# A two-layer graph network: first-layer vector operands move to PSUM, second-layer gathers drop a wait

## The chip, the core and the metric

The kernel runs on one core of one Trainium2 chip. The metric is device microseconds (us) of one execution. Engines are named as in the profile: PE is TensorE (PEld its weight loads), DVE is VectorE, ACT is ScalarE, POOL is GpSimd, SP is SyncE.

## The reference

There are 12500 nodes with 64 features and 400000 edges, sorted by target. Each layer adds to the node rows the result of a message pass:

```python
h = relu(layernorm(x))
# layer 0: per edge, then summed over the edges of a target
e   = silu(layernorm(concat(h[src], edge_attr_32) @ W1 + b1))
agg = segment_sum(silu(e @ W2 + b2), dst)
x   = x + layernorm(silu(concat(agg, h) @ Wu + bu))
h = relu(layernorm(x))
# layer 1: plain sum of source rows, then a two-layer perceptron per node
agg = segment_sum(h[src], dst)
x   = x + relu((h + agg) @ M1 + c1) @ M2 + c2
```

## The kernel before

All engines run hand-written programs that meet only in semaphores. Edges are cut into 391 blocks of 1024 (8 columns of 128). Row tables lie in HBM; the rows of a block's sources come by 8 indirect DMAs (one a column, 128 rows of 256 bytes), which POOL issues into one of the slots of `gat` (L725).

**First layer** (all 391 blocks, written out without a loop; a step is one block, and each engine does different stages of several blocks in a step). The stages of block n, with their lines:

- POOL gathers into slot n mod 4, after block n-4's slot was read (`g_z`).
- PE multiplies the edge features into one of two PSUM banks (L738).
- DVE adds gathered rows and product, "z" (L1018, `z_ready`); this frees the slot.
- ACT squares (L959), DVE sums squares for four blocks (L1000) and makes 1/sqrt of the variance in 12 short steps (L274 to L283, tile `st`).
- DVE multiplies z by it (L1041, `normalised`); PE transposes (L745); ACT applies Silu (L973, "hidden").
- PE second product (L751), ACT Silu (L761), PE transposes back (L756), ACT copies (L765).
- DVE writes the block's one-hot of target offsets in its window of 40 nodes (L777, `one_hot`, operands `winf` and `rel_all`).
- PE sums over the window: 8 matmuls into one of two PSUM banks `ag[0]`, `ag[1]` (L770, `window_sums`). DVE adds the two halves into the column tile `cT` (L810, L814; semaphore `g_add`).

In one step j, PE does window sums of block j-14, edge product of block j+1, then the transposes and second product of older blocks. DVE does z of block j, normalising of j-6, one-hot of j-12, adding of j-15. PSUM has 8 banks, two each for `zp`, `tp`, `mp`, `ag`.

**Second layer** (36 rounds in a hardware loop; a round has 2 tiles of 128 nodes and 3 gathered blocks). Most edges are not gathered: a matrix of counts is built per tile and multiplied with all node rows. Per tile there are 16 chunks: DVE makes one-hots of keys for two chunks (L1684, L1686), PE multiplies pairs of them (L1628, 4 matmuls a chunk, semaphore `d_use`), ACT copies the counts out (L1577), and PE then multiplies the tile before with the rows (L1607, 7 matmuls a chunk). Between them, PE sums each gathered block once a round (L770, at chunks 8, 19 and 29 of the round's 32; semaphore `k_sum`). Of the 3 slots of `gat`, slot j is gathered again after three waits: for the indices of the next block, which ACT converts (L790, `k_idx`, at chunks 10, 21 and 31, itself after `k_sum`); for `k_sum`; and, column by column c, for `d_use` to reach chunk `SUMMED[j] + 2 + 4*c//3` of the round before, so that the 8 columns are spread over some 9 chunks.

Of the kernel before, what the change touches and what calls it, by code (L numbers as in the profile page):

```python
# [16 lines left out]
def build_gnn(nc, x, src, dst, src_rows, dst_rows, dst_heads, head_cols, edge_quads, W1, b1, g1, be1, W2, b2, Wu, bu, gn, bn, M1, c1, M2, c2, out):  # L17
    f32, bf16, i32, i16 = mybir.dt.float32, mybir.dt.bfloat16, mybir.dt.int32, mybir.dt.int16
    ALU = mybir.AluOpType
# [43 lines left out]
    with ctx:  # L63
# [202 lines left out]
        HALF = 6  # L266
        RSTD = 12

        def rstd_step(v, k, total, y, t):

            if k == 0:
                return v.tensor_scalar(total, total, 1.0 / F, EPS, ALU.mult, ALU.add)  # L274
            if k == 1:
                return v.tensor_scalar(t.bitcast(i32), total.bitcast(i32), 1, None, ALU.logical_shift_right)
            if k == 2:
                return v.tensor_scalar(y.bitcast(i32), t.bitcast(i32), -1.0, float(0x5F3759DF), ALU.mult, ALU.add)
            if k % 3 == 0:
                return v.scalar_tensor_tensor(t, y, -0.5, y, ALU.mult, ALU.mult)  # L280
            if k % 3 == 1:
                return v.tensor_tensor(t, t, total, ALU.mult)
            return v.scalar_tensor_tensor(y, t, 1.5, y, ALU.add, ALU.mult)  # L283

        def rstd(v, total, y, t, step, base):

# [485 lines left out]
                               start=(k == 0), stop=(k == PAIRS - 1))  # L772
            return mm

        def one_hot(v, j, rel):

            return v.tensor_tensor(oh[:, j, :, :], per_tile(winf[:, :], BC), bcast(rel, WIN), ALU.is_equal)  # L777

        def block_of(t, n):

# [82 lines left out]
        g_sum = sem("l0_window_summed")  # L863
        g_even = sem("l0_even_sums_added")
        g_add = sem("l0_sums_added")

# [13 lines left out]
        with nc.Block() as block:  # L882
# [25 lines left out]
            @block.tensor  # L908
            def _(pe):
                def edges(e, j):  # L910

                    s, n = lagged(e, j, 0)
                    if there(n):

                        wait(pe, g_ea[s], rows_before(e, j) * 16 + 16)
                        wait(pe, g_z, n + 1 - 2)
                        edge_products(pe, s, zp[j % 2]).then_inc(g_ep, 1)

                def step(e, j):
                    s, n = lagged(e, j, WSUM)  # L920
                    if there(n):

                        wait(pe, g_msg, n + 1)
                        wait(pe, g_oh, n + 1)
                        wait(pe, g_add, n + 1 - 2)
                        window_sums(pe, s, msg[:, s, :, :], ag[(j - WSUM) % 2]).then_inc(g_sum, 1)
                    edges(e, j + EARLY)
                    s, n = lagged(e, j, TURN)
                    if there(n):

                        wait(pe, g_n, n + 1)
                        wait(pe, g_h, n + 1 - 2)
                        transposes(pe, s, tp[(j - TURN) % 2]).then_inc(g_t, 1)
                    s, n = lagged(e, j, BACK)
                    if there(n):

                        wait(pe, g_mt, n + 1)
                        wait(pe, g_msg, n)
                        back_transposes(pe, (j - BACK) % 2).then_inc(g_bt, 1)
                    s, n = lagged(e, j, SECOND)  # L940
                    if there(n):

                        wait(pe, g_h, n + 1)
                        wait(pe, g_mt, n)
                        second_products(pe, s).then_inc(g_m, 1)
                with pe.If(flagged(pe) == 0):
                    for j in range(EARLY):
                        edges(0, j)
                    rounds(step, WSUM)
# [43 lines left out]
            def _(v):  # L993
# [9 lines left out]
                def chain(e, j, k):  # L1003

                    _, q = whole_round(e, j, 1)
                    if in_rounds(q):
                        wait(v, g_ra if k else g_red, q * RSTD + k if k else q + 1)
                        rstd_step(v, k, st[:, 0, :], st[:, 1, :], st[:, 2, :]).then_inc(g_ra, 1)

                def z_ready(e, j):  # L1010

# [10 lines left out]
                def sums_added(e, j):  # L1022

                    s, n = lagged(e, j, WADD)
                    if there(n):
                        wait(v, g_sum, n + 1)
                        wait(v, g_add, n)
                        of = ag[(j - WADD) % 2]
                        to = window_of(v, n)
                        add_even(v, to, of).then_inc(g_even, 1)  # L1030
                        wait(v, g_even, n + 1)
                        add_odd(v, to, of).then_inc(g_add, 1)

                def normalised(e, j):

                    s, n = lagged(e, j, NORMED)
                    if there(n):
                        if s == 0:
                            wait(v, g_ra, (rows_before(e, j - NORMED) + 1) * RSTD)
                        wait(v, g_t, n + 1 - UN)  # L1040
                        v.tensor_tensor(zn[:, s, 0:BC, :], zb[:, (j - NORMED) // UN % 2, s, :, :],  # L1041
                                        bcast(st[:, 1, s * BC:(s + 1) * BC], F), ALU.mult).then_inc(g_n, 1)

                def hots(e, j):

                    s, n = lagged(e, j, HOT)
                    if there(n):
                        wait(v, g_sum, n + 1 - UN)
                        one_hot(v, s, block_of(rel_all, n)).then_inc(g_oh, 1)

                def step(e, j):
                    s = j % UN
# [19 lines left out]
                    else:  # L1072
                        hots(e, j)
                        sums_added(e, j)
                with v.If(flagged(v) == 0):
                    rounds(step, WADD)

        def general(layer, table):
# [431 lines left out]
        HOTS = ({6: 1}, {4: 2, 7: 3})  # L1510
        ADDS = ({1: -1, 6: 0}, {3: 1})
        TURN_AT, ADD_AT = 4, 5
        SUMMED = (8, CHS + 3, CHS + 13)

        def two(body):

# [18 lines left out]
        with nc.Block() as block:  # L1535
            @block.gpsimd
            def _(pool):
                def step(r, j):
# [2 lines left out]

                    wait(pool, k_sum, n - GN + 1)
                    wait_alone(pool, "gpsimd")
                    for c in range(BC):

                        wait(pool, d_use, (r - 1) * (2 * CHS) + SUMMED[j] + 2 + 4 * c // 3)
                        wait_alone(pool, "gpsimd")
                        gather_column(pool, htab, 0, j, c, g_gat[j])

                def both(r):  # L1550
                    for j in range(GN):
# [313 lines left out]
```

## Time and profile before

| what | us |
|---|---|
| median of 3 runs | 6866.53 (6833.98 to 6909.95) |
| the profiled execution, its own time | 6848.77 |
| its span in the profile | 6847.0 |
| first layer's gathers (3128) | from 198.7 to 4803.6 |
| second layer's gathers (864) | from 5043.4 to 6707.4 |
| busy over the span: POOL, PE, DVE, ACT | 4179.8, 3626.0, 2512.6, 2062.5 |

Busy shares are averages over two layers with different limits, so each layer is to be read from its own stretch. What ended a wait is inferred from semaphores; "remote" means that nothing the profile records ended just before, and "issue" that the engine waited for nothing it shows. The ends of matmuls are modelled.

### The profile page before, as it was taken

How to read it: one execution, taken by the hardware profiler on the slowest of the kernel's cores; microseconds unless marked ns; L12 is line 12 of the kernel's file. 1: busy time of each engine (PE TensorE's matmuls, PEld its weight loads, DVE VectorE, ACT ScalarE, POOL GpSimd, SP SyncE). 2: the span in 40 equal slices, each digit the busy share in tenths (PEclk: the TensorE clock that was granted, in tenths of full speed). 3: DMA queues.
4: the chain of work that ended last, by engine and by line, in shares of the span. 5: the costliest groups of instructions: out<-in, count | busy, mean ns of one | idle time of the engine just before them, and what ended most of it. 6: DMA issues, size and time to landing. Idle time of an engine off the chain costs nothing. (4 is left out here: it accounts for less than half of the span.)

```text
span 6847.0 us, 74878 instructions
## 1 busy us (share of the span) xinstructions
PE 3626.0 (53%) x23503; PEld 2878.6 (42%) x23503; DVE 2512.6 (37%) x5224; ACT 2062.5 (30%) x2933; POOL 4179.8 (61%) x4140
## 2 busy tenths in 40 slices
PE   6334434444434343443444444434658887788887
PEld 5223323323323222232333332223547777777775
DVE  6222222222222222222222222222666565565663
ACT  2012212212212212122121222212345555555554
POOL 3766666666666666666666666666355555556551
PEclk9566666666666666666666666666669999998999
DMA  3111111111111111111111111111110000000001
GB/s 91 40 31 35 34 33 34 35 33 34 34 33 35 33 33 35 33 34 34 34 34 33 34 34 33 33 34 34 33 35 17 17 17 17 17 16 17 17 17 41
DMA packets 266211, 216.80 MB, mean 32 GB/s; under 512 B 148754, under 2 KB 199186, under 8 KB 265490
## 3 DMA queue, kind: packets, MB, share of 16 engines
q0 software_dynamic: 130048, 133.43, 10.3%
q1 hardware_dynamic: 135954, 80.85, 4.2%
q8 instruction: 98, 1.61, 0.1%
q14 instruction: 111, 0.91, 0.0%
HBM read 199.59 MB, written 14.40 MB: 31 GB/s over the span
## 5 line engine op out<-in xcount | busy, mean ns | idle before, releaser
L725 POOL DMA_INDIRECT gat<-layer_rows,idx x3992 | 3999.8, 1002 | 2287.1 <-issue 1212.0
L1018 DVE TENSOR_TENSOR edge_buffers<-ps,gat 128x512 f32<-128x512 f32 x391 | 270.5, 692 | 3291.8 <-remote 2629.2
L756 PE MATMUL ps<-ident,node_buffers 128*128 128x128 f32 x1564 | 311.2, 334 | 1930.5 <-issue 1251.1
L1577 ACT ACTIVATE node_buffers<-ps 125x800 bf16<-125x800 f32 x1152 | 948.3, 838 | 718.5 <-PE ps L1628 574.8
L756 PEld LDWEIGHTS ps<-ident,node_buffers 128*128 128x128 f32 x1564 | 221.2, 171 | 2015.9 <-issue 2015.7
L973 ACT ACTIVATE edge_buffers<-ps,gcol 128x512 f32<-128x512 f32 x391 | 304.5, 779 | 2523.9 <-remote 1740.3
L1628 PE MATMUL ps<-node_buffers 128*128 128x200 bf16 x4608 | 650.2, 266 | 335.5 <-ACT node_buffers L1577 175.5
L1607 PE MATMUL ps<-edge_buffers,node_buffers 125*128 125x192 bf16 x7200 | 814.9, 257 | 5.2 <-issue 5.2
L751 PE MATMUL ps<-edge_buffers,w2d 128*128 128x512 f32 x782 | 560.1, 807 | 340.0 <-ACT node_buffers L761 262.6
L1607 PEld LDWEIGHTS ps<-edge_buffers,node_buffers 125*128 125x128 bf16 x7200 | 708.7, 142 | 18.5 <-issue 16.8
L770 PEld LDWEIGHTS ps<-one_hots,edge_buffers 128*128 128x128 f32 x3128 | 541.9, 246 | 308.1 <-issue 288.2
L1684 DVE TENSOR_TENSOR node_buffers<-iol,node_buffers 128x1024 bf16<-128x1024 bf16 x576 | 398.3, 691 | 649.4 <-PE ps L1628 502.2
L1628 PEld LDWEIGHTS ps<-node_buffers 128*128 128x128 bf16 x4608 | 415.8, 102 | 420.6 <-issue 267.0
L738 PE MATMUL ps<-w1e,edge_buffers 128*128 128x256 f32 x1564 | 510.8, 449 | 138.9 <-issue 80.7
L1686 DVE TENSOR_TENSOR node_buffers<-ioh,node_buffers 128x1600 bf16<-128x1600 bf16 x576 | 568.2, 986 | 0.0
L770 PE MATMUL ps<-one_hots,edge_buffers 128*128 128x80 f32 x3128 | 522.7, 325 | 14.5 <-DVE cT L814 9.6
L745 PE MATMUL ps<-ident,node_buffers 128*128 128x128 f32 x1564 | 303.5, 295 | 292.1 <-issue 290.6
L765 ACT ACTIVATE edge_buffers<-ps 128x512 f32<-128x512 f32 x391 | 232.4, 594 | 695.2 <-remote 607.3
L738 PEld LDWEIGHTS ps<-w1e,edge_buffers 128*128 128x128 f32 x1564 | 324.5, 231 | 162.0 <-issue 126.4
L761 ACT ACTIVATE node_buffers<-ps,b2col 128x512 f32<-128x512 f32 x391 | 269.7, 690 | 399.6 <-remote 297.6
L745 PEld LDWEIGHTS ps<-ident,node_buffers 128*128 128x128 f32 x1564 | 214.3, 151 | 387.7 <-issue 355.3
L751 PEld LDWEIGHTS ps<-edge_buffers,w2d 128*128 128x128 f32 x782 | 153.3, 245 | 379.4 <-issue 378.2
(186 smaller groups left out, 3013.3 us busy)
## 6 DMA issues: line engine op xcount, KB each, us to landing
gat<-layer_rows,idx POOLq DMA_INDIRECT x3992
edge_buffers<-in_edge_quads SPq DMA_DIRECT2D x391, 128.0 KB
node_buffers<-in_x SPq DMA_DIRECT2D x5, 625.0 KB
layer_rows<-node_buffers SPq DMA_DIRECT2D x25, 125.0 KB
residual_rows<-node_buffers SPq DMA_DIRECT2D x5, 625.0 KB
layer_rows<-node_buffers SPq DMA_DIRECT2D x5, 625.0 KB
node_buffers<-residual_rows SPq DMA_DIRECT2D x5, 625.0 KB
out<-node_buffers SPq DMA_DIRECT2D x25, 125.0 KB
```

Source lines behind the costliest of these rows:

```text
L725: pool.indirect_dma_start(out=gat[:, j, c, :], out_offset=None, in_=table[:, :], in_offset=bass.IndirectOffsetOnAxis(ap=idx[:, half, j, c: ...
L738: mm = pe.matmul(o[:, k * 4 * F:(k + 1) * 4 * F], ea[:, j, k, :], w1e[:, :], start=True, stop=True)
L745: mm = pe.transpose(o[:, k * 128:(k + 1) * 128], zn[:, j, 2 * k:2 * k + 2, :].rearrange("p c f -> p (c f)"), ident[:, :])
L751: return pe.matmul(mp[0][:, 0:PAIRS * 128], w2d[:, :], hT[:, j, :], start=True, stop=True)
L756: mm = pe.transpose(mp[1][:, k * 128:(k + 1) * 128], msgT[:, half, k * 128:(k + 1) * 128], ident[:, :])
L770: mm = pe.matmul(to[:, 0:2 * WIN], rows_of[:, 2 * k:2 * k + 2, :].rearrange("p c f -> p (c f)"), oh[:, j, 2 * k:2 * k + 2, :].rearrange("p ...
L973: a.activation(hT[:, s, :], tp[(j - HID) % 2][:, 0:PAIRS * 128], ACT.Silu, bias=gcol[:, 1:2], scale=gcol[:, 0:1]).then_inc(g_h, 1)
L1577: a.activation(cnt[0:TP, s, ch * 8 * T:(ch + 1) * 8 * T].rearrange("p (b k) -> p b k", b=2), built[ch % 2][0:TP, :, :], ACT.Copy).then_inc ...
L1607: mm = pe.matmul(wide, cnt[0:TP, s, t:t + (GW - 1) * T + 1:T], hparts[:, t, :, :].rearrange("p k f -> p (k f)"), start=(t == 0), stop=(t = ...
L1628: mm = pe.matmul(built[ch % 2][:, i // 2, (i % 2) * 2 * T:(i % 2 + 1) * 2 * T], ohl[:, ch // 2 % 2, k // 2, :, k % 2], ohk[:, ch // 2 % 2, ...
L1684: v.tensor_tensor(ohl[:, g % 2, :, :, :], iol[:, :, :].unsqueeze(1).broadcast_to([128, GP // 2, 128, 2]), spread(keyl, d, g, 128), ALU.is_ ...
L1686: v.tensor_tensor(ohk[:, g % 2, :, :, :], ioh[:, :, :].unsqueeze(1).broadcast_to([128, GP // 2, 2 * T, 2]), spread(keyh, d, g, 2 * T), ALU ...
```

## The change

Three things. In the first layer, DVE's one-hot and its normalising multiply each read one operand from PSUM in place of SBUF: the numbers 0 to 39 (copied there once) and the inverse deviation (the last of the 12 steps writes it there). The bank for them is the second window-sum bank, so all window sums now go to `ag[0]`, and PE's sums of a block wait until DVE has added those of the block before (`g_add`, n in place of n-1). In the second layer, the per-column waits for `d_use` are gone: `gather` issues the 8 columns after `k_idx` and `k_sum`. No instruction changes its place in the order of its engine.

```diff
-        def rstd_step(v, k, total, y, t):
+        def rstd_step(v, k, total, y, t, result=None):
...
-            return v.scalar_tensor_tensor(y, t, 1.5, y, ALU.add, ALU.mult)
+            return v.scalar_tensor_tensor(y if result is None or k + 1 < RSTD else result, t, 1.5, y, ALU.add, ALU.mult)
...
-        def one_hot(v, j, rel):
+        numbers = ps[:, 7, 0:WIN]
+        inverse = ps[:, 7, 64:64 + UN * BC]
+
+        def one_hot(v, j, rel, of=None):
...
-            return v.tensor_tensor(oh[:, j, :, :], per_tile(winf[:, :], BC), bcast(rel, WIN), ALU.is_equal)
+            return v.tensor_tensor(oh[:, j, :, :], per_tile(winf[:, :] if of is None else of, BC), bcast(rel, WIN), ALU.is_equal)
...
-                        wait(pe, g_add, n + 1 - 2)
-                        window_sums(pe, s, msg[:, s, :, :], ag[(j - WSUM) % 2]).then_inc(g_sum, 1)
+                        wait(pe, g_add, n)
+                        window_sums(pe, s, msg[:, s, :, :], ag[0]).then_inc(g_sum, 1)
...
-                        rstd_step(v, k, st[:, 0, :], st[:, 1, :], st[:, 2, :]).then_inc(g_ra, 1)
+                        rstd_step(v, k, st[:, 0, :], st[:, 1, :], st[:, 2, :], inverse).then_inc(g_ra, 1)
...
-                        of = ag[(j - WADD) % 2]
                         to = window_of(v, n)
-                        add_even(v, to, of).then_inc(g_even, 1)
+                        add_even(v, to, ag[0]).then_inc(g_even, 1)
                         wait(v, g_even, n + 1)
-                        add_odd(v, to, of).then_inc(g_add, 1)
+                        add_odd(v, to, ag[0]).then_inc(g_add, 1)
...
-                                        bcast(st[:, 1, s * BC:(s + 1) * BC], F), ALU.mult).then_inc(g_n, 1)
+                                        bcast(inverse[:, s * BC:(s + 1) * BC], F), ALU.mult).then_inc(g_n, 1)
...
-                        one_hot(v, s, block_of(rel_all, n)).then_inc(g_oh, 1)
+                        wait(v, g_num, 1)
+                        one_hot(v, s, block_of(rel_all, n), numbers).then_inc(g_oh, 1)
...
+                    v.tensor_copy(numbers, winf[:, :]).then_inc(g_num, 1)
                     rounds(step, WADD)
...
                     wait(pool, k_sum, n - GN + 1)
                     wait_alone(pool, "gpsimd")
-                    for c in range(BC):
-
-                        wait(pool, d_use, (r - 1) * (2 * CHS) + SUMMED[j] + 2 + 4 * c // 3)
-                        wait_alone(pool, "gpsimd")
-                        gather_column(pool, htab, 0, j, c, g_gat[j])
+                    gather(pool, htab, 0, j, g_gat[j])
```

## Rows read from the trace of the kernel before

**Rows 1.** By stretch: busy us (x) of PE, PEld, DVE, ACT, POOL; TensorE clock, DMA, GB/s.

```profile
2000.00:3000.00 1000.00, 414.83 (x1870) 299.92 (x1868) 264.95 (x707) 204.17 (x296) 657.43 (x680) 0.66 0.16 34
...
5400.00:6000.00 600.00, 482.70 (x4670) 444.40 (x4668) 360.48 (x551) 345.02 (x476) 341.05 (x309) 0.92 0.09 17
```

**Rows 2.** Gathers of 1000 to 4600, by line, then durations min/median/max.

```profile
L725 POOL DMA_INDIRECT gat<-layer_rows,idx x2435 | 2359.1, 969 | 1241.1 <-issue 744.0 <-DVE edge_buffers L1018 448.9 <-ACT idx L801 48.2
...
L725 POOL DMA_INDIRECT gat<-layer_rows,idx x2435: 941/947/1460, 1000.2 to 4599.0; - x188
```

**Rows 3.** DVE's groups by line, 1000 to 4600.

```profile
L1018 DVE TENSOR_TENSOR edge_buffers<-ps,gat 128x512 f32<-128x512 f32 x303 | 209.6, 692 | 2552.9 <-remote 2117.2 <-PE ps L738 320.2 <-issue 112.3
L1041 DVE TENSOR_TENSOR node_buffers<-edge_buffers,st 128x512 f32<-128x512 f32 x303 | 207.7, 686 | 2.8 <-issue 0.2
...
L777 DVE TENSOR_TENSOR one_hots<-winf,rel_all 128x320 f32<-128x320 bf16 x303 | 147.0, 485 | 0.0
```

**Rows 4.** Timeline, first layer: start, duration, instruction, idle before it and releaser.

```profile
2002.25 0.99 POOL L725 DMA_INDIRECT gat<-layer_rows,idx  x1 [5.66 <-DVE edge_buffers L1018]
...
2004.58 0.69 DVE L1041 TENSOR_TENSOR node_buffers<-edge_buffers,st 128x512 f32<-128x512 f32 x1
...
2004.80 1.30 POOL L725 DMA_INDIRECT gat<-layer_rows,idx  x1 [0.30 <-issue]
...
2007.72 0.94 POOL L725 DMA_INDIRECT gat<-layer_rows,idx  x1 [0.30 <-issue]
...
2008.15 0.69 DVE L1018 TENSOR_TENSOR edge_buffers<-ps,gat 128x512 f32<-128x512 f32 x1 [0.82 <-PE ps L738]
...
2008.97 1.29 POOL L725 DMA_INDIRECT gat<-layer_rows,idx  x1 [0.31 <-issue]
...
2009.35 0.48 DVE L777 TENSOR_TENSOR one_hots<-winf,rel_all 128x320 f32<-128x320 bf16 x1
```

**Rows 5.** Timeline of POOL: gathers behind a long wait, and one last gather ahead.

```profile
1966.57 1.04 POOL L725 DMA_INDIRECT gat<-layer_rows,idx  x1 [6.42 <-DVE edge_buffers L1018]
...
1995.64 0.95 POOL L725 DMA_INDIRECT gat<-layer_rows,idx  x1 [0.30 <-issue]
...
2049.39 0.99 POOL L725 DMA_INDIRECT gat<-layer_rows,idx  x1 [6.20 <-DVE edge_buffers L1018]
...
2109.05 1.03 POOL L725 DMA_INDIRECT gat<-layer_rows,idx  x1 [7.36 <-DVE edge_buffers L1018]
```

**Rows 6.** Timeline around one such wait: edge product, z, window sums, window add.

```profile
1976.48 1.07 PE L738 MATMUL ps<-w1e,edge_buffers 128*128 128x256 f32 x4
...
2000.77 0.69 DVE L1018 TENSOR_TENSOR edge_buffers<-ps,gat 128x512 f32<-128x512 f32 x1 [16.06 <-remote]
...
2001.21 1.83 PE L770 MATMUL ps<-one_hots,edge_buffers 128*128 128x80 f32 x8
...
2003.80 0.20 DVE L814 TENSOR_TENSOR cT<-cT,ps 64x40 f32 x1
```

**Rows 7.** Timeline, second layer: index conversion, first gather of a burst, a wait within.

```profile
5598.96 0.20 ACT L790 ACTIVATE idx<-src_all 128x8 int32 x1
5600.17 0.98 POOL L725 DMA_INDIRECT gat<-layer_rows,idx  x1 [5.10 <-PE ps L1628]
...
5609.87 1.24 POOL L725 DMA_INDIRECT gat<-layer_rows,idx  x1 [1.76 <-PE ps L1628]
```

**Rows 8.** Count copies of ACT by stretch (busy, count), then three from the timeline.

```profile
5074.00:5090.00 16.00, 6.03 (x8) 1.00 0.12 24
...
5400.00:6000.00 600.00, 338.46 (x412) 0.92 0.09 17
...
5646.45 2.74 ACT L1577 ACTIVATE node_buffers<-ps 125x800 bf16<-125x800 f32 x3
```

**Rows 9.** Gathers in the first of those stretches; window sums in the second layer.

```profile
5074.00:5090.00 16.00, 12.64 (x12) 1.00 0.12 24
...
L770 PE MATMUL ps<-one_hots,gat 128*128 128x80 f32 x720 | 121.1, 325 | 0.0
```

More of the change, by code:

```diff
@@ L865, in build_gnn @@
         g_add = sem("l0_sums_added")
+        g_num = sem("l0_numbers_ready")
         NORMED, TURN, HID, SECOND, FEAT, BACK, MSG, HOT, WSUM, WADD = 6, 8, 9, 10, 11, 12, 13, 12, 14, 15
@@ L1512, in build_gnn @@
         TURN_AT, ADD_AT = 4, 5
-        SUMMED = (8, CHS + 3, CHS + 13)
         def two(body):
```

## The prediction, made before the changed kernel ran

> **What bounds the kernel now.** I read the stretches first, since the busy shares of the whole span mix two layers. In the first layer POOL is the busiest engine, 657 of 1000 us, and PE is busy 415; in the second PE leads with 483 of 600 us, POOL 341 [rows 1]. So the first layer is read from POOL's waits, the second from PE's pace.
>
> First layer: the gathers by line show 2435 of them in 2359.1 us busy and 1241.1 idle, 3600.2 together or 1.478 us a gather, 11.83 us a block of 8 [rows 2]. The least that POOL needs is 0.947 (median) plus the 0.30 between two gathers, 1.25 us, 10.0 a block. What lies between has two parts: gathers that last longer than the median, and long waits for DVE's z (L1018), which frees a slot [rows 2, 5].
>
> The waits come in a rhythm. POOL restarts at 1966.57, 2002.25, 2049.39 and 2109.05, after waits of 6.42, 5.66, 6.20 and 7.36 us [rows 4, 5]; between them I count 24, 32 and 40 gathers, thus 3, 4 and 5 blocks in 35.68, 47.14 and 59.66 us: 11.89, 11.79 and 11.93 us a block. The timeline around the second says why it waits. PE's edge product is recorded from 1976.48 for 1.07 us, but the z that needs nothing else still missing starts only at 2000.77, some 23 us later, and 5 us after POOL's last gather began at 1995.64 [rows 5, 6]. While gathers stream, PE's results are signalled late; when POOL runs out of slots and stops, they come through, several z's follow each other, and POOL restarts. I don't know what delays the signals; the rows only show that it goes with unbroken gathers. So POOL plus a stop of some 6 us is the bound of the first layer, and the number of z's that get through around a stop sets the length of a run.
>
> Second layer: ACT's count copies give the pace of the chunks, 412 in 600 us or 1.456 us each; undisturbed, three take 2.74 us, 0.91 each [rows 8]. Gathers slow PE here too.
>
> **The change part by part.** *PSUM operands of DVE.* A gather is longer where it meets the one-hot or the normalising multiply: 1.30 us beside L1041, 1.29 beside L777 and L1041, but 0.94 beside L1018, which has one operand in PSUM already [rows 4]. Moving an operand of both should take all gathers to the median: 969 less 947 is 22 ns, times 3128 gathers, 69 us, all on POOL's path. The Trainium skill (SBUF — State Buffer, section "SBUF: two separate sides") has this as a lock: a vector operation with two SBUF inputs and GpSimd shut each other out of a shared port pair for a whole instruction. By that rule, were each of these operations met by a gather, a block would hold POOL up by both durations, estimated 1.17 us, 458 us in all; the trace agrees in which operations hurt, not in how much, since few meet a gather at its critical part.
>
> Does the PSUM operand cost DVE time? L1018 takes 692 ns with it, L1041 686 without, both 512 elements [rows 3]: 6 ns on each of two operations in 391 blocks, 5 us, and for the one-hot the same per element: its 485 ns for 320 elements against 686 for 512 is a slope of 1.05 ns, so bf16 from SBUF gains it nothing now. DVE idles 2552.9 of 3600 us before L1018, which hides it; at the worst it is 5 us. The one copy of the numbers is a single small operation. The Trainium skill (VectorE: DVE Perf Modes, section "Why PSUM operands drop a tier") says that a PSUM operand costs a vector operation its faster modes, which would speak against the change; the slope in the row shows no such mode in use, so by it the sum stays.
>
> *One bank for window sums.* PE's sums of a block now wait for DVE's add of the block before, and behind that wait stand PE's edge product of the next block, its transposes and second products; z of the next block waits for that edge product. At the restart shown the sums began at 2001.21 and the add ended at 2004.00 [rows 6]: 2.8 us later. Between 2000.77 and 2008.15 three z's started [rows 4, 6], 3.7 us a step. With the wait a step is DVE's z, normalising, one-hot and adds (0.69, 0.69, 0.49 and about 0.4), then the sums (1.0 to 1.83) and edge product (1.07): 4.4 to 5.2 us. So two, at times three, z's get through where three did. While signals are late the wait should cost nothing, as they come through in order anyway. I expect runs of four and five blocks to become runs of three and four. The price is small, because a shorter run has a shorter wait: the run of three cost 11.89 us a block, and its 24 gathers took 30.02 us, so it held hardly any of the collisions that go. If all runs become like it, the first layer changes by 11.89 less 11.83, times 391: plus 24 us. If the mix stays, minus 69. Nothing tells which end is nearer, as one block fewer is what I expect of most but not all; I take the middle, minus 23 us.
>
> *Second layer.* The waits that go are not what starts a burst. ACT converts the indices at 5598.96 to 5599.16, and the first gather starts at 5600.17 [rows 7]; the profile lists PE's pairs as the releaser, but the pairs up to chunk 21 that this burst asks for were done, and the conversion sits behind chunk 21's copy on ACT. That wait stays. What goes is the wait inside a burst, 1.76 us at 5609.87 [rows 7]. The gathers then land earlier, for which nobody waits: window sums sit idle for 0.0 us in this layer [rows 9]. What is late next is PE's pace. Early in the layer, where POOL was behind and no such wait held it, 8 copies took 16 us, 2.0 us a chunk, while 12 gathers ran, 1.33 us each [rows 8, 9]. A round of 24 such gathers takes 32 us and lets 16 chunks pass; the other 16 at 0.91 take 14.6; 46.6 in all, against 32 times 1.456, 46.6 now. So zero. With free chunks at 1.0 us it is plus 1.4 us in 35 rounds, plus 49; below zero I see 20 at most, from instructions that POOL drops.
>
> Sum: minus 23 and zero, so the profiled execution's 6848.8 us becomes 6826. It stands 17.8 us under the median of the runs, so I predict 6844 us.
>
> **The rivals.** *The collisions go and runs don't shorten.* For: PE's signals come in order and late, so PE's running ahead may be worth nothing. Then minus 69; if runs of four become the rule, 40.0 plus 6.20 is 11.55 us a block, minus 110. That is 6757 to 6798. Against: the 2.8 us in the row.
>
> *The new wait turns into the bound (slower).* Place: PE's window sums after each restart. It decides if only one z gets through before signals turn late, besides the one that comes late: runs of two blocks, 16 gathers in 20.0 plus a wait of 5.66, 12.83 us a block. If they alternate with runs of three, five blocks take 61.3 us, 12.27 a block, 0.44 more, plus 172: 7038. For: a step of 5.2 us against some 7.4 us of window. Against: the second z needs one step only.
>
> *Unbroken bursts cost the second layer (slower).* The wait inside a burst is a breath for PE. If each of 105 bursts loses it, up to 1.76 us is lost each, 185 us; half of that, with the forecast's minus 23, gives 6936. For: PE's late signals in the first layer grow with the length of a run. Against: the balance of 46.6 us above. The Trainium skill (SBUF — State Buffer, same section) says that PE never waits on another engine for SBUF, and that DMA and compute don't slow each other; by it this rival would be nil, but 2.0 against 0.91 us a chunk says that gathers do slow PE's work somehow.
>
> *It does nothing in the second layer, and in the first gains and losses cancel*: that lies within the forecast.
>
> **How the numbers follow.** A measurement of this kernel can tell about 1% from no change. The forecast, within 1% of 6866.5, has 0.46 (its own range 6798 to 6890); the gain without shorter runs 0.26; the new wait as bound 0.15; the costly bursts 0.13, of which a part stays under 1%. So faster 0.26, same 0.47, slower 0.27. The range runs from 6755, the far end of the gain, to 6985, beyond the costly bursts and short of the worst of the new wait.
>
> **What would show it.** In the profile after: first-layer gathers at a mean of 947 to 950 ns; POOL's waits for z more in number, near 5.7 us each; window sums (L770's heirs) waiting for DVE's second add; second-layer bursts without a wait inside, starting as now a microsecond after ACT's index conversion; and some 412 count copies in 600 us. I'd be wrong if the first layer's gathers were over by 4750 or only after 4900, or if the copies fell under 400 in 600 us.

## The result, and the profile after

The changed kernel takes 6913.93 us (median of 32 runs, 6888.59 to 6985.93) against 6870.65 for the kernel before on the same chip: a ratio of 1.0066, 95% interval 1.0046 to 1.0086. It is slower by 0.5 to 0.9 per cent. On a second chip the ratio was 1.0088 (1.0053 to 1.0123). The forecast was a little faster, so its sign was wrong.

The profiled execution has a span of 6931.0 us against 6847.0. From first to last gather the first layer takes 4658.0 us (200.8 to 4858.9) where it took 4604.9: 53 us more. Between the layers lie 251.6 us, 12 more, and the second layer's gathers take 1680.2 us, 16 more. The other 3 us of the 84 lie at the two ends.

First the two stretches of [rows 1], with the same columns:

```profile
2000.00:3000.00 1000.00, 452.73 (x1826) 336.13 (x1826) 256.79 (x689) 201.26 (x289) 631.06 (x668) 0.66 0.15 33
5400.00:6000.00 600.00, 492.65 (x4823) 451.47 (x4822) 372.84 (x570) 352.92 (x489) 382.13 (x320) 0.93 0.09 17
```

POOL issues fewer gathers in 1000 us of the first layer (668 for 680) and is busy for less. Now the groups by line of 1000 to 4600, which answer to [rows 2, 3]: gathers, z, normalising, one-hot.

```profile
L725 POOL DMA_INDIRECT gat<-layer_rows,idx x2411 | 2280.4, 946 | 1321.4 <-issue 831.3 <-DVE edge_buffers L1022 477.0 <-ACT idx L804 13.2
...
L1022 DVE TENSOR_TENSOR edge_buffers<-ps,gat 128x512 f32<-128x512 f32 x302 | 209.0, 692 | 2564.8 <-remote 2049.2 <-PE ps L738 316.5 <-issue 198.2
L1044 DVE TENSOR_TENSOR node_buffers<-edge_buffers,ps 128x512 f32<-128x512 f32 x302 | 205.2, 680 | 2.6
...
L780 DVE TENSOR_TENSOR one_hots<-ps,rel_all 128x320 f32<-128x320 f32 x302 | 146.1, 484 | 0.2 <-issue 0.2
```

A gather lasts 946 ns where it lasted 969, just as forecast, and the operations on PSUM operands cost DVE nothing (680 and 484 ns for 686 and 485). But POOL's idle time went from 1241.1 us for 2435 gathers to 1321.4 for 2411, from 510 to 548 ns a gather. It gives back the 23 ns and 15 more: 1.494 us a gather in all, 1.479 before.

The idle time shows in POOL's timeline, gathers behind a long wait (compare [rows 5]):

```profile
1912.93 0.95 POOL L725 DMA_INDIRECT gat<-layer_rows,idx  x1 [4.58 <-issue]
1948.57 0.94 POOL L725 DMA_INDIRECT gat<-layer_rows,idx  x1 [5.93 <-DVE edge_buffers L1022]
1984.25 0.95 POOL L725 DMA_INDIRECT gat<-layer_rows,idx  x1 [5.25 <-DVE edge_buffers L1022]
2008.49 0.95 POOL L725 DMA_INDIRECT gat<-layer_rows,idx  x1 [4.52 <-issue]
2044.21 0.95 POOL L725 DMA_INDIRECT gat<-layer_rows,idx  x1 [5.32 <-DVE edge_buffers L1022]
```

From restart to restart there are now 35.7, 35.7, 24.2 and 35.7 us: runs of three, three, two and three blocks. Over the whole layer I count 82 runs of three blocks, 56 of two and 3 of four; before, 55 of four, 29 of three and 12 of five. On average a stop lasted 5.3 us after three blocks, 6.3 after four and 7.7 after five in the trace before, and lasts 4.1 after two and 5.5 after three now. So the runs shortened more than forecast, and there are 143 stops of over 3 us in place of 101.

PE's waits of 1000 to 4600 (engine, line, waited for: total, times, longest) show the new wait at the window sums, where before 5.3 us stood:

```profile
PE ps L770 <- DVE cT L817: 527.9, 89, 14.0
```

And the step round a restart, as z, add, sums and edge product have it (compare [rows 6]):

```profile
1947.10 0.69 DVE L1022 TENSOR_TENSOR edge_buffers<-ps,gat 128x512 f32<-128x512 f32 x1 [13.91 <-remote]
...
1948.91 0.20 DVE L817 TENSOR_TENSOR cT<-cT,ps 64x40 f32 x1
...
1950.23 1.83 PE L770 MATMUL ps<-one_hots,edge_buffers 128*128 128x80 f32 x8
...
1951.86 1.17 PE L738 MATMUL ps<-w1e,edge_buffers 128*128 128x256 f32 x4
...
1953.06 0.69 DVE L1022 TENSOR_TENSOR edge_buffers<-ps,gat 128x512 f32<-128x512 f32 x1 [3.95 <-PE ps L738]
```

The second z comes 5.96 us after the first; before, the three z's behind the stop at 2000 came 4.5 and 2.8 us apart (2000.77, 2005.31, 2008.15). The sums stand behind the add, the edge product behind the sums, z behind the edge product.

### The profile page after: what moved, and what is told of

Same layout as the page of the kernel before. It is cut to its first block and busy times, and to the rows that moved or that the text cites. A ratio compares the mean times of both kernels' runs of the same rounds, so it can differ in the third digit from the quotient of the medians.

```text
span 6931.0 us, 73562 instructions
## 1 busy us (share of the span) xinstructions
PE 3853.0 (56%) x23503; PEld 3069.9 (44%) x23503; DVE 2500.6 (36%) x5225; ACT 2071.0 (30%) x2933; POOL 4144.1 (60%) x4140
## 5 line engine op out<-in xcount | busy, mean ns | idle before, releaser
L770 PE MATMUL ps<-one_hots,edge_buffers 128*128 128x80 f32 x3128 | 622.8, 365 | 1684.6 <-DVE cT L817 617.6
L770 PEld LDWEIGHTS ps<-one_hots,edge_buffers 128*128 128x128 f32 x3128 | 574.9, 273 | 2050.4 <-issue 1581.0
L738 PE MATMUL ps<-w1e,edge_buffers 128*128 128x256 f32 x1564 | 645.6, 556 | 87.4 <-DVE edge_buffers L1022 59.3
L756 PE MATMUL ps<-ident,node_buffers 128*128 128x128 f32 x1564 | 316.9, 340 | 617.3 <-ACT edge_buffers L765 330.4
L751 PE MATMUL ps<-edge_buffers,w2d 128*128 128x512 f32 x782 | 517.1, 749 | 174.4 <-ACT node_buffers L761 162.1
L756 PEld LDWEIGHTS ps<-ident,node_buffers 128*128 128x128 f32 x1564 | 244.6, 180 | 646.2 <-issue 645.9
L738 PEld LDWEIGHTS ps<-w1e,edge_buffers 128*128 128x128 f32 x1564 | 399.5, 281 | 149.1 <-issue 92.7
L745 PE MATMUL ps<-ident,node_buffers 128*128 128x128 f32 x1564 | 329.2, 350 | 0.0
L745 PEld LDWEIGHTS ps<-ident,node_buffers 128*128 128x128 f32 x1564 | 280.4, 191 | 82.4 <-issue 46.4
L1044 DVE TENSOR_TENSOR node_buffers<-edge_buffers,ps 128x512 f32<-128x512 f32 x391 | 265.6, 680 | 3.5
```

The lines of the kernel that those rows point to most:

```text
L738: mm = pe.matmul(o[:, k * 4 * F:(k + 1) * 4 * F], ea[:, j, k, :], w1e[:, :], start=True, stop=True)
L745: mm = pe.transpose(o[:, k * 128:(k + 1) * 128], zn[:, j, 2 * k:2 * k + 2, :].rearrange("p c f -> p (c f)"), ident[:, :])
L751: return pe.matmul(mp[0][:, 0:PAIRS * 128], w2d[:, :], hT[:, j, :], start=True, stop=True)
L756: mm = pe.transpose(mp[1][:, k * 128:(k + 1) * 128], msgT[:, half, k * 128:(k + 1) * 128], ident[:, :])
L770: mm = pe.matmul(to[:, 0:2 * WIN], rows_of[:, 2 * k:2 * k + 2, :].rearrange("p c f -> p (c f)"), oh[:, j, 2 * k:2 * k + 2, :].rearrange("p ...
```

## The experiments

Seventeen kernels beside the change ran, in five groups, each on a chip of its own; the kernel before ran along each time (6733 to 6868 us, by chip), so ratios are to be compared, not times. Its trace is that of the first chip throughout. In the expectations, theory W says that the wait for the one bank costs the time of the first layer, B that unbroken bursts cost the second layer; S and Q are explained where they appear, and L, which names two different rivals, O and P in the expectation itself.

### The change taken apart

**The second layer alone.** Before, with the burst of 8 gathers without waits between them:

```
-                    for c in range(BC):
-                        wait(pool, d_use, (r - 1) * (2 * CHS) + SUMMED[j] + 2 + 4 * c // 3)
-                        wait_alone(pool, "gpsimd")
-                        gather_column(pool, htab, 0, j, c, g_gat[j])
+                    gather(pool, htab, 0, j, g_gat[j])
```

> The kernel before with only the second layer's edit (no wait for the pair products inside a burst). Theory W (the first layer's wait for the adds costs more than its operands give): 0 to +15 us against before, ratio 1.000 to 1.002, and in the profile the first layer's gathers as before (mean 969 ns). Rival B (unbroken bursts slow the second layer): +40 to +70 us, ratio 1.006 to 1.010.

Ratio 1.0047 (1.0023 to 1.0072): 32 us, between the two theories. Its gathers of the second layer take 1620.5 us; in the next two kernels, which keep the old waits, 1573.0 and 1571.8 on the same chip. The pace of the count copies on ACT (5200 to 6400, the rows of this kernel, then of the one-bank kernel below):

```profile
L1573 ACT ACTIVATE node_buffers<-ps 125x800 bf16<-125x800 f32 x841 | 691.8, 838 | 496.2 <-PE ps L1624 422.9 <-remote 51.5 <-issue 2.4
```

```profile
L1577 ACT ACTIVATE node_buffers<-ps 125x800 bf16<-125x800 f32 x875 | 721.1, 838 | 467.3 <-PE ps L1628 390.5 <-remote 42.0 <-issue 12.5
```

841 copies in 1200 us against 875: 1.427 us a chunk against 1.371, with more waiting for PE. So bursts without a breath do slow PE here, by a third to a half of what that rival had priced in the prediction.

**The first layer alone.** The change without its last piece, so that the second layer keeps its old waits:

```
+                    for c in range(BC):
+                        wait(pool, d_use, (r - 1) * (2 * CHS) + SUMMED[j] + 2 + 4 * c // 3)
...
-                    gather(pool, htab, 0, j, g_gat[j])
```

> The changed kernel with the second layer's per-column waits put back: the first layer's edits alone. Theory W: +30 to +55 us against before, ratio 1.004 to 1.008; runs of POOL of two and three blocks. Rival B: 0 or below, ratio 0.990 to 1.000.

Ratio 1.0126 (1.0081 to 1.0170), more than expected.

**One bank alone.** Before, with the window sums of all blocks in one bank; operands stay in SBUF:

```
-                        wait(pe, g_add, n + 1 - 2)
-                        window_sums(pe, s, msg[:, s, :, :], ag[(j - WSUM) % 2]).then_inc(g_sum, 1)
+                        wait(pe, g_add, n)
+                        window_sums(pe, s, msg[:, s, :, :], ag[0]).then_inc(g_sum, 1)
-                        of = ag[(j - WADD) % 2]
+                        of = ag[0]
```

> The kernel before with one bank for the window sums and the wait for the adds of the block before; the vector operands stay in SBUF, the second layer stays as before. Theory W: the wait by itself costs +110 to +130 us (ratio 1.016 to 1.019), gathers still 969 ns. Rival O (reading PSUM is what costs the vector engine, the wait is free): ratio 1.000.

Ratio 1.0092 (1.0058 to 1.0125), half of the price that W expected. From first to last gather the first layer takes 4551.8 us where it is untouched (the second-layer kernel above), 4602.9 with one bank, 4614.7 with one bank and PSUM operands. The wait alone thus costs 51 us, and PSUM operands, which the sum had put at minus 69, bring nothing or a little loss. POOL's gathers in 1000 to 4600, one bank alone and then the whole first layer of the change:

```profile
L725 POOL DMA_INDIRECT gat<-layer_rows,idx x2440 | 2353.3, 964 | 1248.0 <-issue 775.2 <-DVE edge_buffers L1018 440.8 <-ACT idx L801 32.0
```

```profile
L725 POOL DMA_INDIRECT gat<-layer_rows,idx x2435 | 2297.4, 943 | 1303.0 <-issue 788.9 <-DVE edge_buffers L1022 508.3 <-ACT idx L804 5.8
```

Each gather is 21 ns shorter (943 for 964), the idle time is 24 ns a gather longer. The runs show where it goes. Untouched, 77 of this chip's 97 stops come after four blocks; with one bank 116 of 124 come after three. Runs of two (28 of 131) appear only with the shorter gathers on top. The wait itself, in the one-bank kernel (PE's waits):

```profile
PE ps L770 <- DVE cT L814: 736.8, 100, 21.0
```

**The sums a step later.** The change, with one-hot and window sums moved from lags 12 and 14 to 13 and 15, to give the add more time:

```
-        NORMED, TURN, HID, SECOND, FEAT, BACK, MSG, HOT, WSUM, WADD = 6, 8, 9, 10, 11, 12, 13, 12, 14, 15
+        NORMED, TURN, HID, SECOND, FEAT, BACK, MSG, HOT, WSUM, WADD = 6, 8, 9, 10, 11, 12, 13, 13, 15, 15
```

> The changed kernel with TensorE's window sums one step later (WSUM 15 in place of 14, and the one-hot 13 in place of 12), so that the edge product of the next block no longer stands behind the wait for the newest add. Theory W: the wait's cost goes, the 69 us of the shorter gathers stay: -70 to -40 us against before, ratio 0.990 to 0.994. Rival L (one bank is too few wherever the sums stand; the wait moves to the vector engine's adds): +30 to +50 us, ratio 1.004 to 1.008.

Ratio 1.0305 (1.0270 to 1.0339). I had taken this as a mend; it is by far the worst of the four. Sums and adds now stand in the same step, so DVE's adds wait for sums that PE starts in that step. The trace shows what that does: the late signals are now waited for at the add (DVE's waits of 1000 to 4600), while z waits only 308.0 us for such signals.

```profile
DVE cT L813 <- remote: 1839.5, 132, 29.3
```

The first layer takes 4718.0 us, 103 more than the first layer of the change. The second layer's gathers take 1640.8 us, a second kernel with bursts on this chip against the 1573.0 and 1571.8 without.

**The change again**, on the chip of the next three:

> The change as it is, on one chip with the next three. Its halves measured apart gave 1.0126 (first layer) and 1.0047 (second layer). If the halves add up: 1.014 to 1.020. If the 1.0066 of the first comparison holds on every chip: 1.004 to 1.009, and then the halves overlap or the chips differ.

1.0088 (1.0053 to 1.0123), which fits the first comparison and not the sum of the two halves, 1.017. On its chip the second layer's gathers took 1653.0 us, and 1621.9, 1639.1 and 1663.4 in three kernels with the old waits, so there the bursts cost no more than these differ. The halves were measured on another chip, whose untouched kernel is 116 us quicker; the whole change did not run there, so whether chips or the sum differ stays open.

### Does POOL's time count?

In theory S, POOL's gathers and stops of some fixed length add up, which is what the prediction's first term took for granted. In theory Q, POOL runs ahead of something that takes some 1.4 us for each gather, and the stops only make up for it.

**A mark beside each gather.** Before, with a small memset ahead of each first-layer gather (and one wait a block, on the memset of the block before):

```
+                        for c in range(BC):
+                            mark = pool.memset(dst_n[:, c:c + 1], 0)
+                            gather_column(pool, ptab, j // UN, s, c, g_gat[s])
+                        mark.then_inc(g_mark, 1)
```

> Before, with one small memset of 128x1 int32 (0.10 us in the set-up of this program) ahead of each of the 3128 gathers of the first layer, and one wait more a block. Theory S (POOL's time and its stops add up, so what a gather gains or loses is gained or lost in the end): at least 3128 times 0.10, 313 us, a ratio of 1.045 or more. Rival P (POOL's stop ends when PE's late signals come, whatever POOL did before, so time on POOL only shortens the stop): under 1.015, with stops shorter than the 6.3 us of before. In between, the share of 313 us that shows is the share of a gather's time that counts; then the 69 us that the PSUM operands take off are worth that share.

1.0016 (0.9994 to 1.0039). This told nothing: the memset fits into the 0.305 us that lie between two gathers anyway, and gathers still start 1.25 us apart.

**Three slots ahead:**

```
-        AHEAD = 4
+        AHEAD = 3
```

> Before, with gathers let only 3 blocks ahead of z, not 4. Nothing else is changed. Theory W (each run of POOL ends in a stop of some 5.5 to 6.3 us, so what counts is how many blocks a run holds): runs lose one block each, 3.8 to 2.8 on average, 10.0 + 6.0/2.8 = 12.1 us a block against 11.8, some 120 us: 1.012 to 1.022. Rival L (signals are late for as long as gathers stream, so a shorter run stops as often as its slots run out but the stop is shorter): stops of 4 to 5 us and within 0.7 per cent. If it is faster, fewer gathers in flight help PE.

0.9995 (0.9957 to 1.0032), with runs of four and three blocks and stops of 6.5 and 5.3 us as before. So the number of slots does not set the length of a run. I had expected a loss.

**Half of the gathers.** Only the even columns are gathered from the fifth block on, so half of the rows in z are old ones (the counts that z waits for are halved too):

```
-                        gather(pool, ptab, j // UN, s, g_gat[s])
+                        for c in range(0, BC, 1 if n < UN else 2):
+                            gather_column(pool, ptab, j // UN, s, c, g_gat[s])
```

> Before, with only the even four of the eight columns of a block gathered in the first layer (from the fifth block on), so half of the rows in z are stale; nothing else is changed. If gathers that stream are what holds up PE's signals: PE's edge products and z's follow each other in a step of 3.7 to 5.2 us throughout, POOL needs 5.0 us a block, and the first layer falls from 4605 us to 2000 to 2600. If PE's signals are late for another reason, the stops of 6 us stay and a block takes 5.0 plus 6.0/3.8, 6.6 us or more, 2600 us and over.

0.6856 (0.6826 to 0.6886). The first layer falls to 2460 us, in the range of the first reading. The 1548 gathers left out save 2132 us against the 4591.8 of the kernel with three slots, 1.38 us each, more than the 1.25 that POOL needs for one. For each of the 1580 gathers left, though, it takes 1.56 us, so not all of the time goes by gathers. The stops of over 3 us are shorter: 3.6 and 3.8 us after 12 and 16 gathers, as 48 of the 77 are. The 4.1, 5.3, 6.3 and 7.7 us after 16, 24, 32 and 40 gathers of the change and of before lie near a line with a slope of 0.15 us a gather, from which theory Q comes: 1.25 plus 0.15.

**Gathers spaced, and a pause once a block.** Two small memsets ahead of each gather, or eight ahead of each block, each with the same one wait a block:

```
+                        for c in range(BC):
+                            pool.memset(dst_n[:, c:c + 1], 0)
+                            mark = pool.memset(reln[:, c:c + 1], 0)
+                            gather_column(pool, ptab, j // UN, s, c, g_gat[s])
```

```
+                        for c in range(BC):
+                            mark = pool.memset(dst_n[:, c:c + 1], 0)
+                        mark.then_inc(g_mark, 1)
                         gather(pool, ptab, j // UN, s, g_gat[s])
```

> Before, with two small memsets (0.117 us each in the run with one) ahead of each gather of the first layer. One memset fitted into the 0.305 us between two gathers (0.19 us besides it), so it tested nothing of POOL's time; two make the gap 0.42 us, gathers 1.37 us from start to start instead of 1.25. Theory Q (the stops make up for POOL running ahead of something that takes some 1.40 us a gather: stops were 4.1, 5.3, 6.3 and 7.7 us after 16, 24, 32 and 40 gathers, and 3.7 after 16 when half of the gathers were left out, a slope of 0.15 us a gather): a ratio of 0.985 to 1.006, stops of 1.5 to 4 us. Theory S (POOL's time and stops of a fixed length add up): plus 3128 times 0.12, 375 us, ratio 1.045 or more, stops of 5 to 6.5 us.

> Before, with eight such memsets ahead of the first gather of each block and none between its gathers: a pause of some 0.8 us more a block, gathers otherwise 1.25 us apart. Theory Q: like the spaced gathers, 0.985 to 1.006, stops shorter by about 0.8 us for each block of a run. Theory S: 391 times 0.8, 313 us, 1.04 or more.

0.9962 (0.9930 to 0.9994) and 1.0050 (1.0022 to 1.0078). Both fall to Q's side, but again they were no test of POOL's time: memsets can start 0.03 us apart, so two still fit between most gathers (2626 of 3127 gaps stay at 0.3 us), and eight take 0.35 us. The two memsets did change the stops: 70 of over 3 us, and 212 pauses of 1 to 2 us, where the trace before has 101 and 11. z still waits for late signals, 2229.8 us of 1000 to 4600.

**One bank, and the first layer of the change, each with the two memsets** (the edits above put together):

> The one-bank wait alone, with two memsets ahead of each gather as in the first of these runs. If the wait costs time because PE has only the short while around a stop in which its signals are punctual (window theory), and spaced gathers make signals punctual, the ratio to the first of these runs is 1.000 to 1.004. If the wait costs by itself or the spacing doesn't help PE, it stays at 1.006 to 1.012 over it.

> The first layer of the change (one bank and PSUM operands; the second layer as before), with two memsets ahead of each gather. By theory Q the shorter gathers are worth nothing here too: within 0.4 per cent of the run before this one. If POOL's time counts, 69 us, 1 per cent, below it.

1.0115 (1.0071 to 1.0158) and 1.0124 (1.0082 to 1.0167). Since nothing was really spaced, the first says only that the wait costs 1.5 per cent over the run with two memsets, above both expectations. The second repeats what one bank showed: PSUM operands bring nothing (943.5 against 960.8 ns a gather over the layer, and 0.1 per cent more time).

**Gathers spaced wider.** A memset that does not fit, 128x270, each behind the one before it:

```
+        held = sb("held", [128, 270])
...
-                        gather(pool, ptab, j // UN, s, g_gat[s])
+                        for c in range(BC):
+                            wait(pool, g_mark, n * BC + c)
+                            pool.memset(held[:, :], 0.0).then_inc(g_mark, 1)
+                            gather_column(pool, ptab, j // UN, s, c, g_gat[s])
```

> Before, with a memset of 128x270 float32 (0.27 us by the 0.62 of 625 elements in the set-up) ahead of each gather of the first layer, behind the memset before it; two small memsets still fitted into the 0.305 us between gathers, this one should make it 0.43 to 0.48, 0.12 to 0.17 us a gather on POOL's path. Theory S (POOL's time counts): plus 375 to 530 us, a ratio of 1.05 to 1.08. Theory Q (POOL only runs ahead of something that needs some 1.40 us a gather, and the stops make up for it): 0.99 to 1.01, and the stops at one length of run shorter by 0.12 to 0.17 us times the gathers of the run, 2 to 4 us.

0.9932 (0.9897 to 0.9968): with some 0.2 us more of POOL's time for each of 3128 gathers, 630 us in all, the kernel is faster by 0.3 to 1.0 per cent. Theory S is out. POOL's timeline, and its groups and its only wait in 1000 to 4600:

```profile
2000.06 0.34 POOL L908 MEMSET held<- 128x270 f32 x1
2000.56 0.95 POOL L726 DMA_INDIRECT gat<-layer_rows,idx  x1 [0.17 <-issue]
2001.51 0.34 POOL L908 MEMSET held<- 128x270 f32 x1
2002.01 0.95 POOL L726 DMA_INDIRECT gat<-layer_rows,idx  x1 [0.16 <-issue]
```

```profile
L726 POOL DMA_INDIRECT gat<-layer_rows,idx x2476 | 2355.3, 951 | 407.4 <-issue 407.4
L908 POOL MEMSET held<- 128x270 f32 x2475 | 842.0, 340 | 1.5
```

```profile
POOL gat L726 <- issue: 407.4, 2476, 0.2
```

Gathers start 1.453 us apart, and POOL never stops: not one gap over 0.6 us in the layer, where there were 101 stops of over 3 us. In the same time it issues 2476 gathers, where before it issued 2435; most of that may be the chip, as the untouched first layer issues 2469 on the other quick one (the second-layer kernel), and takes 4551.8 us where this one takes 4548.9. The gain itself stands on the ratio alone, taken on one chip. And z no longer waits for late signals; DVE's waits in the same stretch, of before (which answers to the z row of [rows 3]) and of this kernel:

```profile
DVE edge_buffers L1018 <- remote: 2117.2, 123, 32.1
```

```profile
DVE edge_buffers L1023 <- DMA gat<-layer_rows,idx: 2030.3, 233, 10.0
```

"Remote", with waits up to 32.1 us, was the mark of a signal that came long after PE's record: in all 123 of these waits the last of z's semaphores to rise was that of the edge product. It is gone from z. PE now runs ahead, and z waits for the rows it adds.

**Spaced closer.** The same with 128x200:

```
-        held = sb("held", [128, 270])
+        held = sb("held", [128, 200])
```

> Before, with a memset of 128x200 float32 ahead of each gather of the first layer instead of 128x270: 0.28 us instead of 0.34, so 1.39 us from start to start instead of 1.453. If signals stay punctual, the first layer is 3128 times 1.39, 4350 us, 200 us under the 4549 of the wider spacing: a ratio of 0.960 to 0.970 to before. If what lies behind needs 1.40 us a gather or more, stops return: 0.975 to 1.000.

0.9880 (0.9827 to 0.9934). The memset takes 281 ns and gathers start 1.395 us apart, but there are 38 stops of over 3 us again, the first after 24 blocks and the others after 7 to 17, and the layer takes 4557 us, 1.457 a gather, where the wider spacing took 4549 and 1.454. So if Q's something is a time for each gather, it takes some 1.45 to 1.46 us, a little more than the slope said. The line doesn't hold here: but for the first, these stops last 3.5 to 4.2 us, however long the run. Its rows for 1000 to 4600 show the late signals back as well:

```profile
DVE edge_buffers L1023 <- remote: 1688.5, 134, 29.1
```

### Where does the one-bank wait cost?

**Sums last in PE's step**, with one bank and, as its control, with two. The block of window sums moves behind the second products:

```
-                        wait(pe, g_msg, n + 1)
-                        wait(pe, g_oh, n + 1)
-                        wait(pe, g_add, n)
-                        window_sums(pe, s, msg[:, s, :, :], ag[0]).then_inc(g_sum, 1)
                     edges(e, j + EARLY)
...
                         second_products(pe, s).then_inc(g_m, 1)
+                        wait(pe, g_msg, n + 1)
+                        wait(pe, g_oh, n + 1)
+                        wait(pe, g_add, n)
+                        window_sums(pe, s, msg[:, s, :, :], ag[0]).then_inc(g_sum, 1)
```

> The one-bank wait alone, with the window sums at the end of PE's step instead of its start, so that the next edge product, transposes and second products don't stand behind the wait. If the price (1.0092 in the run of the wait alone) is what stands behind it on PE: 0.998 to 1.004. If it is the adds' place on DVE: 1.006 to 1.012, as before.

> Before, two banks, with the window sums at the end of PE's step. Control of the second of these runs: 0.996 to 1.004 if the place of the sums alone does nothing; under 0.996 if the edge product, now ahead of the sums, brings z forward by the sums' 1.0 us and lets another block through near a stop.

1.0205 (1.0140 to 1.0271) and 1.0089 (1.0054 to 1.0124). Both miss. Moving the sums costs 0.9 per cent by itself, and the wait costs 1.2 per cent over that, though PE's wait for the add falls from 736.8 us to 233.2:

```profile
PE ps L770 <- DVE cT L814: 233.2, 33, 17.3
```

What makes the price is not shown by this. In PE's order the next step's edge product still stands behind the sums, only a step later. And in both kernels, as in the one with the sums a step later, DVE's add now waits for the late signals, 1808.0 and 1870.3 us. Stops after four blocks were 7.9 and 6.5 us.

**Adds early on DVE.** One bank, with both adds right behind z:

```
                         z_ready(e, j)
+                        sums_added(e, j)
                         normalised(e, j)
...
                         hots(e, j)
-                        sums_added(e, j)
```

> The one-bank wait alone, with DVE's two adds right behind z, ahead of the normalising multiply and the one-hot, so that the bank comes free 1.2 us earlier in a step. If the price is the longer step (window theory: 3.7 us a step without the wait, 4.3 with it, so fewer steps near a stop): 0.998 to 1.004. If DVE now waits for the sums ahead of its other work and a step is as long again: 1.006 to 1.02.

1.0051 (1.0017 to 1.0085), against 1.0092 for one bank alone: nearer to the mend than to no effect, with overlapping intervals on two chips. PE's wait falls from 736.8 us to 157.8, and runs of six and seven blocks appear, 11 of 91:

```profile
PE ps L770 <- DVE cT L814: 157.8, 15, 19.5
```

**The first layer of the change, spaced wider** (one bank, PSUM operands, old second layer, the memset of 128x270):

> The first layer of the change (one bank, PSUM operands; second layer as before) with the memset of 128x270 ahead of each gather. Window theory (the one-bank wait costs only by making the step longer in the short while in which signals are punctual): no stops, 0.989 to 0.998, as the wider spacing gave with two banks. If the wait costs by itself: 1.000 to 1.010, with stops for z.

0.9860 (0.9813 to 0.9907), the lowest ratio of all kernels that gather every row, and faster than both before and the change. Its first layer takes 4548.0 us, where the same spacing with two banks took 4548.9: both are POOL's own pace, 1.453 us times 3128. There are no stops. The wait is still there (first row, PE's waits), but nothing comes of it; z waits for its rows (second row, DVE's):

```profile
PE ps L771 <- DVE cT L818: 568.8, 114, 9.8
...
DVE edge_buffers L1027 <- DMA gat<-layer_rows,idx: 2047.3, 235, 10.1
```

So 568.8 us of waiting for the add cost nothing once PE's signals come in time, where 527.9 us of it in the change cost time. That fits the window theory: the loss of the first layer needs two things together, a longer step and signals that are punctual mostly round a stop.

## Why the prediction was wrong

- **What bounds the first layer.** Half right. The stops for late signals were read correctly, and that z's get through mostly round a stop. Wrong was "POOL plus a stop of some 6 us is the bound". POOL's own pace could go from 1.25 us a gather to 1.395 and 1.453, and the layer took 1.457 and 1.454 (first to last gather, divided by 3128). At 1.25 it took 1.455 on one chip and 1.472 on another untouched, and on the first of these 1.472 with one bank and 1.475 with shorter gathers as well. So some 1.455 us a gather was the least measured, and what POOL's faster pace gained was lost again in stops. At 1.453 POOL's pace and this least fall together.
- **Collisions, minus 69 us, "all on POOL's path".** This is the step that failed. Gathers went to 946 ns, as forecast, but the layer with one bank took 4602.9 us without PSUM operands and 4614.7 with them, and 630 us more on POOL cost nothing. The term is zero: the time taken off the gathers came back as idle time of POOL. The rows had a hint: stops of 5.66, 6.20 and 7.36 us behind 24, 32 and 40 gathers [rows 4, 5] grow by about 0.1 us a gather. I used this against the price of shorter runs ("a shorter run has a shorter wait") and didn't ask what it says about a shorter gather.
- **One bank.** The mechanism was right, its size off. Forecast: runs of four and five become runs of three and four, 24 us at most. Measured: with one bank alone nearly all runs have three blocks, close to the forecast, but this cost 51 us in the traces of one chip and 0.58 to 1.25 per cent (39 to 84 us) in its runs. The runs of two are not in that kernel; they appear where the gathers are shorter too. The step round a stop was forecast at 4.4 to 5.2 us and took 5.96 in the one shown above.
- **First layer, minus 23 us.** It is plus 53 between the traces before and after: the gain was nothing and the wait cost about twice its upper price.
- **Second layer, zero, bounds minus 20 and plus 49.** Inside its bounds in the change: 16 us between its traces, nothing visible on a second chip. On a third, the runs with bursts alone cost 32 us, and the second layer's gathers took 48 and 68 us more in two kernels with bursts, the second beyond the bound. That ACT's index conversion starts the bursts was right: POOL's waits in the second layer are now for it alone, 54 times in 5200 to 6400, with no wait for PE's pairs left. That bursts slow PE, the third rival, holds on that chip, in the runs at a third of its price.
- **What would show it.** The first layer's gathers ended at 4858.9, between the 4750 and 4900 that I had named, and the copies were 423 for 412. Both signs said "right" while the sign of the result was wrong: a band of 150 us on a kernel that moves by 45 tells nothing.

The Trainium skill (SBUF — State Buffer, section "SBUF: two separate sides") has a vector operation with two SBUF inputs and a GpSimd operation that reads SBUF shut each other out. The trace agrees in direction, 969 to 946 ns with one operand in PSUM; what the runs add is that this time had no price here.

Still open: what takes 1.455 us a gather, whether all of it goes by gathers, and why it holds up PE's signals to other engines. PSUM operands with two banks for the sums could not be tried, since all eight banks are in use.

## What to carry to other kernels

Before a gain on the busiest engine is booked, see what its stops do: if they grow with the work since the last stop, the engine may only run ahead of something slower, and a faster instruction then only lengthens the stops or brings them sooner. The cheapest test is to make that engine slower on purpose, with an instruction that really takes its time, and to check in the timeline that it does. Here slowing the gathers gave more than speeding them up, and it made a wait that had cost half a per cent or more free.

## What the runs showed of the hardware

- Indirect gathers of 128 rows of 256 bytes, issued 1.25 us apart without a break, go with PE signals that come long after the product is recorded: one some 23 us after, and DVE waited up to 32.1 us for one. Issued 1.453 us apart, no z waited so; at 1.395 us z still waited up to 29.1 us.
- A memset of 0.12 us between two gathers, or two of them, costs POOL nothing where they fit: the gap stays 0.305 us, with two in 2626 of 3127 gaps. One of 0.28 us gave gathers 1.395 us apart, one of 0.34 us 1.453.
- A PSUM operand in place of one in SBUF changed neither the multiply (686 to 680 ns at 512 elements a partition) nor the one-hot (485 to 484 at 320).
